# Three operator blocks on one Trainium2 core: blocks closed without a GpSimd drain, the residual's return behind the barrier, batch 0 of the convolution in halves

## The chip, the cores and the metric

The kernel is one program on one core of a Trainium2 chip (trn2). The metric is the device time of one execution in microseconds. An execution under the hardware profiler gives the trace; its own time is told beside its span.

The engines are PE (TensorE, matrix products; PEld is its weight load), DVE (VectorE), ACT (ScalarE), POOL (GpSimd) and SP (SyncE, which issues DMAs). A "q" behind a name (POOLq) is the queue, or sequencer, of that engine: it handles waits, branches, drains and DMA issues. `L1209` is line 1209 of the kernel before.

## The reference

Four residual layers on x of 4 x 1024 tokens of 128 channels, all in float32:

```python
x = x + attn_a(layernorm(x))      # 16 heads, softmax over covariance terms
x = x + ffn(layernorm(x))         # 8 experts, top 2, SwiGLU of width 256
x = x + attn_b(layernorm(x))      # convolution, then a recurrence over tokens
x = x + ffn(layernorm(x))
```

The part of `attn_b` that the change touches:

```python
def _depthwise_conv_silu(x, w, n):
    pad = K // 2                  # K = 4 taps for each channel
    y = conv(x.T, w, padding=(pad, pad), groups=channels)
    return silu(y[..., :n]).T
q = l2norm(_depthwise_conv_silu(silu(x @ Wq.T + bq), conv_q, n))
k = l2norm(_depthwise_conv_silu(silu(x @ Wk.T + bk), conv_k, n))
v = _depthwise_conv_silu(silu(x @ Wv.T + bv), conv_v, n)
```

## The kernel before

The residual x stays in SBUF as 32 tiles (`NT`) of 128 tokens by 128 channels, 8 (`TB`) to a batch, four batches. The program is a row of blocks, one for each phase: projections for the first attention, attention, its output projection, mixture of experts (`moe`), convolution (`project_conv`), the solve and scan of the recurrence, its output (`delta_out`), and `moe` again. In a block each engine runs a queue of its own, written out by hand, and engines wait on semaphores for one another. `Mem.block` opens a block. On leaving it, every engine issues a drain and all meet at a barrier; then `Mem.clear` opens and closes a second, small block in which SyncE clears the phase's semaphores, with a second barrier. In the trace the drains and barrier waits bear the line at which the block's phase began (L857 for the output projection, L1004 for `moe`, L1574 for the convolution) or L104 for the clearing block.

In `moe` the first four tiles (`ND`) never leave SBUF: they are computed for all experts and added to x by VectorE. In the first layer VectorE also takes their statistics. The other 28 tiles (`NS`) are stored to DRAM (`rows_and_out`) at the start; their rows are sorted by pairs of experts, computed in 83 passes, and GpSimd adds each finished tile of `y` to its rows in DRAM with an indirect DMA that accumulates (L1209), addressed by `ids`. Each is counted by `s_back`. In the first layer SyncE then waits for all of them and loads tiles 4 to 31 of x back, in four DMAs, one for each batch (L1159, semaphores `s_home`), still inside the block.

In `project_conv` the order for a batch of 1024 tokens is: VectorE's statistics of the loaded tiles (`stats`), spreads and scales for the layer norm (`spreads`, `scales`, with ScalarE's root between them), in two groups (batch 0, and batches 1 to 3); ScalarE normalises the eight tiles (L1686); TensorE turns them (L1640) into two PSUM banks of 512 tokens; VectorE copies these (L1776); TensorE projects to k, q and v (L1647) in halves of 512; ScalarE applies bias and SiLU into `u` (L1695); VectorE convolves a channel group over the whole batch (`convolve`: one multiply L1783, three multiply-adds L1785, each over 1024 columns); ScalarE applies the second SiLU (L1707) and squares (L1711). At the end TensorE sums the squares with one-column products (L1660). For batch 0 nothing starts before all eight tiles are there. The batch after is turned and projected between the second and third channel of the batch before.

## Time and profile before

| what | value |
|---|---|
| median of 3 runs | 1746.7 us (1745.49 to 1747.85) |
| profiled execution, its own time | 1750.86 us |
| profiled execution, its span | 1749.1 us (1749.13) |
| busy: PE, DVE, ACT, POOL | 82%, 81%, 58%, 21% |
| first attention, about 67 to 803 us | 736 us |
| convolution block, 1014.3 to 1097.4 us | 83.1 us |
| each `moe` block | 186.2 us |

Span and rows are of the profiled execution. Start times are in microseconds from the span's start. The granted clock is TensorE's, as a share of full speed. An engine is busy only while it computes: waits, branches, drains and DMA issues of the queues aren't counted.

### The profile page before, as it was taken

To read this page: it belongs to the slowest core of one execution; us is meant where nothing else is said; L and a number is where in the kernel's file an instruction comes from. 1 tells how busy PE (TensorE), PEld (TensorE's weight loads), DVE (VectorE), ACT (ScalarE), POOL (GpSimd) and SP (SyncE) were. 2 spreads that over 40 slices of the span, in tenths; PEclk is the share of its full clock that TensorE was granted. 3 is DMA by queue.
4 is the path that set the end of the run, shared out by engine and by line. 5 is a ranking of instruction groups with operands and counts; after the bars stand their busy time and mean duration, and the time that the engine had idled before them with its cause. 6 is when DMAs were issued, how large, how long until landed. Compare 5 with 4: busy or idle time off the path is not lost. (4 is left out here: it accounts for less than half of the span.)

```text
span 1749.1 us, 43064 instructions
## 1 busy us (share of the span) xinstructions
PE 1426.2 (82%) x16319; PEld 860.8 (49%) x16328; DVE 1418.6 (81%) x2716; ACT 1013.6 (58%) x2113; POOL 358.6 (21%) x498
## 2 busy tenths in 40 slices
PE   6699999999999999998899959882510039969997
PEld 3135555555555555546589926641100014435997
DVE  8788899899999999953756578799999989986564
ACT  6268888888888888885556667512542210024564
POOL 7600000000000000000513500000000016555045
PEclk9689999999999999999899977796575569989999
DMA  5421111111111110002121237126224110011222
GB/s 143 142 63 34 33 33 34 34 33 33 34 33 33 34 33 3 4 3 94 56 63 16 27 106 170 42 49 156 64 49 118 43 53 0 1 43 45 59 21 25
DMA packets 88285, 90.00 MB, mean 51 GB/s; under 512 B 20592, under 2 KB 71728, under 8 KB 87568
## 3 DMA queue, kind: packets, MB, share of 16 engines
q1 hardware_dynamic: 73696, 77.20, 17.4%
q0 software_dynamic: 9856, 7.81, 3.0%
q8 instruction: 132, 2.16, 0.5%
q10 hardware_dynamic: 4528, 2.23, 0.5%
q14 instruction: 73, 0.60, 0.1%
HBM read 46.42 MB, written 29.77 MB: 44 GB/s over the span
## 5 line engine op out<-in xcount | busy, mean ns | idle before, releaser
L823 DVE TENSOR_REDUCE att_negmax<-att_ps_max 128x1 f32<-128x1024 f32 x512 | 621.4, 1223 | 75.0 <-PE att_ps_max L691 46.4
L811 ACT ACTIVATE att_probs<-att_ps_prob 128x512 f32<-128x512 f32 x1024 | 556.3, 595 | 136.2 <-PE att_ps_prob L708 132.9
L691 PE MATMUL att_ps_max<-av_k_op,av_q_op 81*32 81x512 bf16 x4096 | 415.5, 394 | 10.9 <-PEq L104 7.3
L708 PE MATMUL att_ps_prob<-av_q_op,av_k_op 99*32 99x512 bf16 x4096 | 409.4, 382 | 3.0 <-DMA av_q_op<-att_nm_parts 1.4
L725 PE MATMUL att_ps_acc<-att_probs,att_vq 128*32 128x256 f32 x4096 | 314.6, 379 | 0.0
L1272 PE MATMUL moe_moe_ps_up<-moe_moe_xgT,moe_moe_wbuf 128*128 x1328 | 178.4, 278 | 0.0
L691 PEld LDWEIGHTS att_ps_max<-av_k_op,av_q_op 81*32 81x32 bf16 x4096 | 114.7, 97 | 129.4 <-DVE att_negmax L823 28.2
L708 PEld LDWEIGHTS att_ps_prob<-av_q_op,av_k_op 99*32 99x32 bf16 x4096 | 108.9, 95 | 140.3 <-ACT att_probs L811 80.0
L725 PEld LDWEIGHTS att_ps_acc<-att_probs,att_vq 128*32 128x32 f32 x4096 | 132.4, 111 | 78.9 <-issue 0.5
L1272 PEld LDWEIGHTS moe_moe_ps_up<-moe_moe_xgT,moe_moe_wbuf 128*128 128x128 f32 x1328 | 164.5, 195 | 0.3 <-issue 0.2
L2519 PE MATMUL out_ps_k<-b_slots 128*128 128x512 bf16 x60 | 23.7, 396 | 148.5 <-PEq L104 141.2
L620 POOL CAST att_nm_parts<-att_nm_rows 16x128 bf16<-16x128 f32 x32 | 9.1, 283 | 629.5 <-ACT att_nm_rows L792 629.5
L2504 POOL TENSOR_TENSOR out_qS<-b_q,out_St 128x1024 f32<-128x1024 f32 x31 | 72.9, 2352 | 283.0 <-DVE out_St L2619 283.0
L2371 ACT ACTIVATE b_slots<-solve_state,solve_decay 128x32 f32<-128x32 f32 x128 | 45.0, 351 | 137.3 <-DVE solve_state L2355 137.3
L1349 ACT ACTIVATE moe_moe_gate<-moe_moe_ps_up 128x256 f32<-128x256 f32 x166 | 63.8, 384 | 91.3 <-PE moe_moe_ps_up L1272 91.3
L1542 DVE SCALAR_TENSOR_TENSOR moe_moe_y<-moe_moe_ps_y,moe_moe_xs,moe_moe_y 128x128 f32 x166 | 58.3, 351 | 57.9 <-issue 54.0
L1341 ACT ACTIVATE moe_moe_wbuf<-all_w_all 128x512 f32 x166 | 103.3, 622 | 0.5 <-issue 0.3
L1282 PE MATMUL moe_moe_ps_y<-all_w_all,moe_moe_hT 128*128 x664 | 101.7, 276 | 1.5 <-DVE moe_moe_y L1542 1.3
L1533 DVE TENSOR_TENSOR moe_moe_hT<-moe_moe_gate,moe_moe_ps_up 128x256 f32<-128x256 f32 x166 | 69.9, 421 | 39.2 <-PE moe_moe_ps_y L1282 31.8
L1282 PEld LDWEIGHTS moe_moe_ps_y<-all_w_all,moe_moe_hT 128*128 128x128 f32 x664 | 87.5, 192 | 2.5 <-issue 2.5
L2519 PEld LDWEIGHTS out_ps_k<-b_slots 128*128 128x128 bf16 x64 | 6.6, 103 | 159.5 <-issue 147.3
L2619 DVE TENSOR_TENSOR_SCAN out_St<-b_a,out_ps_k 128x1024 f32<-128x1024 f32 x31 | 70.9, 2287 | 1.1
(342 smaller groups left out, 2086.3 us busy)
## 6 DMA issues: line engine op xcount, KB each, us to landing
av_k_op<-terms_k SPq DMA_DIRECT2D x48, 216.0 KB
av_q_op<-terms_q SPq DMA_DIRECT2D x144, 72.0 KB
solve_dec_and_windows<-b_k_lane SPq DMA_DIRECT2D x16, 256.0 KB, 4.3
solve_dec_and_windows<-solve_Xw SPq DMA_DIRECT2D x16, 256.0 KB, 3.7
terms_q<-qkv_parts_q SPq DMA_DIRECT2D x8, 384.0 KB, 3.1
terms_k<-qkv_parts_k SPq DMA_DIRECT2D x8, 384.0 KB, 3.4
all_w_all<-in_f_w SPq DMA_DIRECT2D x24, 128.0 KB, 2.5
all_x<-in_a_x ACTq DMA_DIRECT2D x4, 512.0 KB, 7.5
```

Source lines behind the costliest of these rows:

```text
L691: mm = pe.matmul(ps_max[c * STRIP:(c + 1) * STRIP, n % 2, k * CH:(k + 1) * CH], q_op[s][0:R_ALL, qt // CT, h, at:at + STRIP], k_op[s][0:R_ ...
L708: mm = pe.matmul(ps_prob[c * STRIP:(c + 1) * STRIP, j % 2, :], k_op[s][0:R_END, h, at:at + STRIP], q_op[s][0:R_END, half, h, :], start=Tru ...
L725: mm = pe.matmul(ps_acc[half][32 * h:32 * h + 32, cols], vq[:, s % 2, kt, VW * h:VW * h + 32], probs[:, (GH * v + h) % PROBS, cols], start ...
L811: act.activation(probs[:, j % PROBS, :], ps_prob[:, j % 2, :], ACT.Exp).then_inc(s_exp, 1)
L823: dve.tensor_reduce(negmax[:, w % 2, a:a + 1], ps_max[:, n % 2, :], AX.X, ALU.max, negate=True).then_inc(s_maxed, 1)
L1272: mm = pe.matmul(ps_up[n % 3][:, i * P:(i + 1) * P], wbuf[:, n % 3, i * P:(i + 1) * P], xgT[:, bass.ds(row, P)], start=True, stop=True)
L1282: mm = pe.matmul(ps_y[n % 2][:, 0:P], hT[:, n % 3, i * P:(i + 1) * P], wall[:, bass.ds(at0 + (2 * F + i * P), P)], start=(i == 0), stop=(i ...
L1341: act.activation(wbuf[:, n % 3, :], wall[:, bass.ds(at0, 2 * F)], ACT.Copy).then_inc(s_wb, 1)
L1349: act.activation(gate[:, n % 3, :], ps_up[n % 3][:, 0:F], ACT.Silu).then_inc(s_silu, 1)
L1533: dve.tensor_tensor(hT[:, n % 3, :], gate[:, n % 3, :], ps_up[n % 3][:, F:2 * F], ALU.mult).then_inc(s_h, 1)
L2504: pool.tensor_tensor(qS[:, e % 2, :], q[:, b * S:(b + 1) * S], St[:, e % 2, :], ALU.mult).then_inc(s_qS, 1)
L2619: dve.tensor_tensor_scan(St[:, e % 2, :], a[:, tok], ps_k[e % 2][:, :], 0.0, ALU.mult, ALU.add).then_inc(s_S, 1)
```

## The change

Both blocks of a phase, the phase's own and the one that clears its semaphores, are opened with `no_gpsimd_drain=True`: on leaving, GpSimd issues no drain before it goes to the barrier; the other engines still do. In the first `moe` SyncE no longer waits for `s_back` and no longer loads x back. Both now stand at the head of SyncE's queue in `project_conv`, ahead of the load of the output bias. `y` and `ids`, which the scatters still read when the next block begins, are allocated last. In the last layer SyncE waits for `s_back` as before.

In `project_conv` the groups of the layer norm become three: the four tiles that stayed in SBUF, the other four of batch 0, and batches 1 to 3. Batch 0 is normalised, turned, projected, activated and convolved in two halves. A half is 511 (`FIRST`) or 513 columns, since the taps reach one column ahead. ScalarE's root for the third group now stands between the SiLUs of the two halves.

```diff
     def block(self):
         self.ctx.callback(self.clear)
-        return self.ctx.enter_context(self.nc.Block())
+        return self.ctx.enter_context(self.nc.Block(no_gpsimd_drain=True))
     def clear(self):
         numbers = sorted(s.num for s in self.used)
-        with self.nc.Block() as block:
+        with self.nc.Block(no_gpsimd_drain=True) as block:
...
-            sp.wait_ge(s_back, landed)
             if not norm_next:
+                sp.wait_ge(s_back, landed)
                 sp.wait_ge(s_dout, 16)
-            if norm_next:
-                for b in range(B):
-                    some = slice(max(ND, b * TB), (b + 1) * TB)
-                    sp.dma_start(g.x[:, some, :], resid_tiles[:, some, :]).then_inc(g.s_home[b], 16)
...
-        groups = [slice(0, TB), slice(TB, NT)]
+        groups = [slice(0, ND), slice(ND, TB), slice(TB, NT)]
+        stats_of = [0, 1, B]
+        FIRST = CH - (K - 1 - LEFT)
...
+            def project_half(i):
+                pe.wait_ge(s_xnT, i + 1)
+                for w in range(3):
+                    wait_used(pe, s_got, 3 * i + w - 2)
+                    pe.matmul(ps[w][:, :], g.wT[:, 4 + CHANNELS[w], :], xnT[:, i, :],
+                              start=True, stop=True).then_inc(s_mm, 1)
...
-            turn(0)
-            project(0)
+            for i in range(HB):
+                turn(0, i)
+                project_half(i)
             gates(0)
...
+            def silu_half(w, i):
+                act.wait_ge(s_mm, 3 * i + w + 1)
+                act.activation(u[:, w, LEFT + i * CH:LEFT + (i + 1) * CH], ps[w][:, :],
+                               ACT.Silu, bias=g.bias_qkv[:, CHANNELS[w]:CHANNELS[w] + 1]).then_inc(s_got, 1)
...
             act.wait_ge(s_ln, 1)
-            normalise(0)
+            normalise(0, 0)
             roots(1)
             act.wait_ge(s_pad, 2)
             for w in range(3):
-                first_silu(0, w)
+                silu_half(w, 0)
+            act.wait_ge(s_ln, 2)
+            normalise(0, 1)
+            roots(2)
+            for w in range(3):
+                silu_half(w, 1)
...
+            def convolve_half(w, i):
+                dve.wait_ge(s_got, 3 * i + w + 1)
+                if i == 0:
+                    convolve(w, 0, FIRST).then_inc(s_first, 1)
+                else:
+                    dve.wait_ge(s_first, w + 1)
+                    convolve(w, FIRST, S).then_inc(s_y[w], 1)
...
             dve.memset(eps[:, :], LN_EPS).then_inc(s_eps, 1)
-            stats(0)
             spreads(0)
             scales(0)
+            take_turned(0, 0)
+            stats(0)
+            spreads(1)
             stats(1)
+            scales(1)
             stats(2)
-            take_turned(0)
             stats(3)
-            spreads(1)
-            scales(1)
+            spreads(2)
+            convolve_half(0, 0)
+            take_turned(0, 1)
+            scales(2)
+            convolve_half(1, 0)
+            convolve_half(2, 0)
             def body(b, last):
-                convolve(b, 0)
-                convolve(b, 1)
-                if not last:
-                    take_turned(b + 1)
-                convolve(b, 2)
+                for w in range(3):
+                    if w == 2 and not last:
+                        for i in range(HB):
+                            take_turned(b + 1, i)
+                    if b:
+                        convolve_batch(b, w)
+                    else:
+                        convolve_half(w, 1)
...
+            sp.wait_ge(g.s_back, 16 * NS)
+            resid_tiles = scr.xd.rearrange("(p t) c -> p t c", p=P)
+            for b in range(B):
+                some = slice(max(ND, b * TB), (b + 1) * TB)
+                sp.dma_start(g.x[:, some, :], resid_tiles[:, some, :]).then_inc(g.s_home[b], 16)
             sp.dma_start(g.bo[:, :], ins["b_bo"].rearrange("(o c) -> o c", o=1).to_broadcast([P, P])
                          ).then_inc(g.s_bias, 16)
```

## Rows read from the trace of the kernel before

**Rows 1.** Windows: stretch, length, busy time of each engine, granted clock, DMA.

```profile
1014.30:1097.40 83.10, 66.58 (x224) 39.48 (x224) 67.38 (x100) 58.16 (x91) 0.21 (x2) 0.73 0.60 147
```

**Rows 2.** Line 1004, 1000 to 1016 us: duration ns min/median/max, first and last start us.

```profile
L1004 DVEq DRAIN  x1: 360/360/360, 1006.6 to 1006.6; - x1
L1004 POOLq DRAIN  x1: 6717/6717/6717, 1006.9 to 1006.9; - x1
L1004 SPq DRAIN  x1: 122/122/122, 1012.5 to 1012.5; - x1
```

**Rows 3.** Timeline of POOL, last scatter of the first experts: start, us, instruction [idle before].

```profile
1007.44 1.56 POOL L1209 DMA_INDIRECT rows_and_out<-moe_moe_y,moe_moe_ids  x1 [0.30 <-issue]
```

**Rows 4.** Line 1004, 1740 to 1750 us, the end of the program.

```profile
L1004 POOLq DRAIN  x1: 6701/6701/6701, 1741.7 to 1741.7; - x1
...
L1004 SPq DRAIN  x1: 7/7/7, 1745.6 to 1745.6; - x1
```

**Rows 5.** Line 857, the end of the output projection's block.

```profile
L857 DVEq DRAIN  x1: 440/440/440, 827.1 to 827.1; - x1
```

**Rows 6.** Timeline at 828 us, the first experts' first instruction.

```profile
828.07 0.33 SPq L1142 DMA_DIRECT2D rows_and_out<-all_x  x1
```

**Rows 7.** Line 1159, the four loads of x: issue ns, first and last start.

```profile
L1159 SPq DMA_DIRECT2D all_x<-rows_and_out x4: 333/432/433, 1010.7 to 1012.0; - x4
...
DMA to landing us min/median/max: 2.9/5.4/7.2
```

**Rows 8.** Line 1159, the second and third of the four loads alone.

```profile
DMA to landing us min/median/max: 4.4/5.4/6.4
```

**Rows 9.** Timeline of DVE in the convolution block, batch 0 and the start of batch 1.

```profile
1016.73 3.18 DVE L119 BATCH_NORM_STATS2 all_stats<-all_x 128x6 f32<-128x128 f32 x16
1019.83 0.67 DVE L1776 COPY conv_xnT<-conv_ps_x 128x512 f32<-128x512 f32 x1
...
1023.52 0.20 DVE L1757 TENSOR_TENSOR conv_msum<-all_stats 128x24 f32<-128x24 f32 x1
...
1025.10 0.18 DVE L1769 SCALAR_TENSOR_TENSOR all_nmr<-conv_msum,all_rstd 128x24 f32<-128x24 f32 x1
...
1031.97 0.75 DVE L1783 TENSOR_SCALAR conv_y<-conv_u,all_conv 128x1024 f32<-128x1024 f32 x1
1032.75 3.92 DVE L1785 SCALAR_TENSOR_TENSOR conv_y<-conv_u,all_conv,conv_y 128x1024 f32<-128x1024 f32 x3
1036.60 1.28 DVE L1776 COPY conv_xnT<-conv_ps_x 128x512 f32<-128x512 f32 x2
...
1042.48 0.75 DVE L1783 TENSOR_SCALAR conv_y<-conv_u,all_conv 128x1024 f32<-128x1024 f32 x1
```

**Rows 10.** Groups by shape, DVE: count, busy us, mean ns, idle before.

```profile
L1542 DVE SCALAR_TENSOR_TENSOR moe_moe_y<-moe_moe_ps_y,moe_moe_xs,moe_moe_y 128x128 f32 x166 | 58.3, 351 | 57.9 <-issue 54.0 <-PE moe_moe_ps_y L1282 2.9 <-DVE moe_moe_y L1542 0.9
...
L2290 DVE SCALAR_TENSOR_TENSOR solve_whole<-solve_whole,b_ab_lane 128x512 f32<-128x512 f32 x1 | 0.7, 692 | 0.0
```

**Rows 11.** Timeline of ACT in the convolution block.

```profile
1014.33 1.28 ACT L1719 ACT_TABLE_LOAD   x1 [10.19 <-PEq L104]
...
1024.75 1.28 ACT L1695 ACT_TABLE_LOAD   x1
...
1040.11 0.69 ACT L1695 ACTIVATE conv_u<-conv_ps,all_bias_qkv 128x512 f32<-128x512 f32 x1 [1.25 <-PE conv_ps L1647]
1041.75 0.69 ACT L1695 ACTIVATE conv_u<-conv_ps,all_bias_qkv 128x512 f32<-128x512 f32 x1 [0.96 <-PE conv_ps L1647]
```

**Rows 12.** Timeline of PE in the convolution block, the one-column products.

```profile
1062.27 3.73 PE L1660 MATMUL conv_ps_s<-all_ones,conv_sq 128*128 128x1 f32 x32
...
1078.34 18.20 PE L1660 MATMUL conv_ps_s<-all_ones,conv_sq 128*128 128x1 f32 x96
```

**Rows 13.** Windows on either side of 1081.05 us; the third figure from the end is the granted clock.

```profile
1077.70:1081.05 3.35, 3.35 (x27) 2.71 (x25) 3.24 (x4) 2.26 (x3) 0.00 (x0) 1.00 0.57 234
1081.05:1084.50 3.45, 3.45 (x19) 3.45 (x18) 3.38 (x4) 1.51 (x2) 0.00 (x0) 0.50 0.77 134
```

More of the change, by code:

```diff
@@ L1059, in moe @@
         slot = m.sb("slot", [P, NS], mybir.dt.uint32)
-        ids = m.sb("ids", [P, NS, 2], mybir.dt.uint32)
         xs = m.sb("xs", [P, NS, ROW])
@@ L1071, in moe @@
         y_d = m.sb("y_d", [P, ND, P])
+        y = m.sb("y", [P, NS * P])
+        ids = m.sb("ids", [P, NS, 2], mybir.dt.uint32)
         ps_p = m.ps("ps_p", [P, CH])
@@ L1634, in _, with turn @@
         def _(pe):
[L1635 to L1641 removed]
+            def turn(b, i):
+                pe.wait_ge(s_xn[i], b + 1)
+                wait_used(pe, s_xnT, HB * (b - 1) + i + 1)
+                for t in range(CT):
+                    mm = pe.transpose(ps_x[i][:, t * P:(t + 1) * P], xn[:, i, t, :], g.ident[:, :])
+                mm.then_inc(s_turn[i], 1)
+            def project_half(i):
[4 more added lines that the diff above has]
+                              start=True, stop=True).then_inc(s_mm, 1)
             def project(b):
@@ L1680, in _, with normalise @@
         def _(act):
-            def normalise(b):
-                for i in range(HB):
-                    wait_used(act, s_turn[i], b)
-                    for t in range(CT):
-                        tile = b * TB + i * CT + t
-                        ins = act.activation(xn[:, i, t, :], g.x[:, bass.ds(tile, 1), :], ACT.Identity,
-                                             bias=g.nmr[:, bass.ds(tile, 1)], scale=g.rstd[:, bass.ds(tile, 1)])
-                    ins.then_inc(s_xn[i], 1)
+            def normalise(b, i):
+                wait_used(act, s_turn[i], b)
+                for t in range(CT):
+                    tile = b * TB + i * CT + t
+                    ins = act.activation(xn[:, i, t, :], g.x[:, bass.ds(tile, 1), :], ACT.Identity,
+                                         bias=g.nmr[:, bass.ds(tile, 1)], scale=g.rstd[:, bass.ds(tile, 1)])
+                ins.then_inc(s_xn[i], 1)
+            def silu_half(w, i):
+                act.wait_ge(s_mm, 3 * i + w + 1)
+                act.activation(u[:, w, LEFT + i * CH:LEFT + (i + 1) * CH], ps[w][:, :],
+                               ACT.Silu, bias=g.bias_qkv[:, CHANNELS[w]:CHANNELS[w] + 1]).then_inc(s_got, 1)
             def first_silu(b, w):
@@ L1725, in _ @@
             for w in range(3):
-                first_silu(0, w)
+                silu_half(w, 0)
[4 more added lines that the diff above has]
+                silu_half(w, 1)
             def body(b, last):
                 if not last:
-                    act.wait_ge(s_ln, 2)
-                    normalise(b + 1)
+                    act.wait_ge(s_ln, 3)
+                    for i in range(HB):
+                        normalise(b + 1, i)
                 gates(b)
@@ L1770, in scales, with take_turned, convolve @@
                                          op0=ALU.mult, op1=ALU.mult).then_inc(s_ln, 1)
-            def take_turned(b):
-                for i in range(HB):
-                    dve.wait_ge(s_turn[i], b + 1)
-                    wait_used(dve, s_gmm, HB * b)
-                    dve.tensor_copy(xnT[:, i, :], ps_x[i][:, :]).then_inc(s_xnT, 1)
-            def convolve(b, w):
-                dve.wait_ge(s_got, UNITS * b + HB * (w + 1))
-                wait_used(dve, s_z[w], b)
-                taps = Count(dve, s_tap, (K - 1) * (3 * b + w))
+            def take_turned(b, i):
+                dve.wait_ge(s_turn[i], b + 1)
+                wait_used(dve, s_gmm, HB * b)
+                dve.tensor_copy(xnT[:, i, :], ps_x[i][:, :]).then_inc(s_xnT, 1)
+            taps = Count(dve, s_tap)
+            def convolve(w, at, end):
                 by = g.conv[:, CHANNELS[w], :]
-                taps.done(dve.tensor_scalar(y[:, w, :], u[:, w, 0:S], by[:, 0:1], None, ALU.mult))
+                taps.done(dve.tensor_scalar(y[:, w, at:end], u[:, w, at:end], by[:, 0:1], None, ALU.mult))
                 for j in range(1, K):
-                    ins = dve.scalar_tensor_tensor(out=y[:, w, :], in0=u[:, w, j:j + S],
-                                                   scalar=by[:, j:j + 1], in1=y[:, w, :],
+                    ins = dve.scalar_tensor_tensor(out=y[:, w, at:end], in0=u[:, w, at + j:end + j],
+                                                   scalar=by[:, j:j + 1], in1=y[:, w, at:end],
                                                    op0=ALU.mult, op1=ALU.add)
```

21 lines of the change are left out of this document (9 added, 12 removed).

## The prediction

> **What bounds the kernel now.** I read the stages first (busy time of each engine by stretch), then the two places where the change acts: the end of each mixture-of-experts block, and the first 30 us of the convolution block. The convolution stage lasts 83.1 us, with VectorE busy for 67.4 of them, ScalarE for 58.2 and TensorE at a mean granted clock of 0.73 (1.00 is its upper level, 2.4 GHz, 0.50 its lower, 1.2) [rows 1]. From there I went to the instructions of the line that closes the block (the waits of the queues), and to the three engines' timelines.
>
> At the end of the first expert block every engine issues a drain and waits at a barrier. VectorE's drain is over at 1006.6 + 0.36 = 1007.0. SyncE's runs at 1012.5 to 1012.6, because SyncE waits for the scatters and then issues four loads. GpSimd's starts at 1006.9 and takes 6.717 us, to 1013.6: it ends last, and the convolution block starts only at 1014.33 [rows 2, 11]. Two more things are to be seen. The last scatter itself runs from 1007.44 to 1009.00 [rows 3], so the drain goes on 4.6 us after it. And the drain is recorded as started 0.5 us before that scatter: GpSimd's queue runs ahead of its work, so without a drain it stands at the barrier at 1006.9.
>
> At the end of the program it is the same: SyncE, which has waited for the last scatter to land, is ready at 1745.6, GpSimd's drain ends at 1741.7 + 6.7 = 1748.4, the program at 1749.1 [rows 4]. Where GpSimd was idle, nothing is to be had: between the output projection and the first expert block, VectorE's drain ends at 827.1 + 0.44 = 827.5 and the next block's first DMA is issued at 828.07 [rows 5, 6]. That 0.6 us is the price of two barriers, and no long GpSimd drain is in it.
>
> In the convolution stage VectorE sets the pace: one channel of a batch (one multiply, three multiply-adds over 1024 columns) takes 1036.60 - 1031.97 = 4.63 us, and batch 1 starts at 1042.48 [rows 9]. From there the later batches run in VectorE's time. So the question for this stage is one number: when does VectorE start batch 1?
>
> **Part 1, the end of the program.** Without GpSimd's drain the last barrier waits for SyncE. The gain is 1748.4 - 1745.6 = 2.8 us [rows 4]. Its bounds: the full 2.8, or only the 0.7 us between the drain's end and the span's end, if what GpSimd does after its last scatter has to be over before the program counts as finished. I take 2.8, since the profiled run's own time (1750.86) is only 1.73 over its span (1749.13).
>
> **Part 2, the start of the convolution block.** SyncE's wait for the scatters and its four loads move behind the barrier, and GpSimd's drain is gone. Last at the barrier is then VectorE at 1007.0, and with 0.6 for two barriers [rows 5, 6] the block starts at 1007.6 instead of 1014.33, 6.7 us earlier. If the barrier had to wait for the last scatter's own end (1009.00), it would be 1009.6. The loads themselves don't move: SyncE still issues them from 1010.70 on, and they land 2.9, 4.4, 6.4 and 7.2 us after their issue [rows 7, 8], that is at about 1013.6, 1015.5, 1018.0 and 1019.2. The load of the output bias goes behind them in SyncE's queue and is wanted much later. The batch-0 loads were hidden before behind the drain; now they are what VectorE waits for.
>
> **Part 3, the new order in batch 0, step by step.** The head of the chain stays: table load, root, scales, four normalised tiles, four transposes, VectorE's copy. In the trace of before that copy starts at 1019.83 and takes 0.67, so it is over 6.2 us after the block's start [rows 9, 11]. Here it is some 0.25 less, because no statistics of loaded tiles stand ahead of the root: 5.9, or 1013.5. VectorE idles for about 3 us of that, from its scales to its copy. Then it has the first loaded tiles: four statistics at 3.18 / 16 = 0.2 each and small operations, 1015.3. Eight statistics from 1015.5 (second load) to 1017.2, two small ones, then it waits for the third load at 1018.0. Sixteen statistics, 3.2, to 1021.2. Spreads of the last group: its seven small operations with the root between them take 1023.52 to 1025.28, of which I give 0.9 to the spreads and 0.5 to the scales [rows 9]: 1022.1.
>
> A half convolution is what the trace doesn't have. A multiply-add over 1024 columns is 1.285, of 128 columns 0.351, one of 512 (in another stage) 0.692 [rows 9, 10]. By the line through the first two, 512 columns take 0.75. So 0.69 to 0.75, I take 0.71; the multiply, 0.75 at full width, I put at 0.48 (between its half, 0.38, and 0.52 by the same rule). A half is 0.48 + 3 x 0.71 + 0.04 of gaps = 2.65 (2.45 to 2.8), two are 5.3 instead of 4.63, so six of them cost 2.0 us more of VectorE than three whole channels (0.8 to 2.9).
>
> From 1022.1: one half to 1024.75, the copy of the second turned half 0.7 to 1025.45, scales 0.5 to 1025.95, four halves, 10.6, to 1036.55. There the copies for batch 1 begin; before, they began at 1036.60 [rows 9]. So the whole of the 6.7 us has gone by then: about 3 us into waiting for the transposes and 1 into waiting for the loads, 2.0 into the halves (1.7 by here), the rest into small operations and a first group of its own.
>
> Behind the copies VectorE has only 1.2 + 2.65 of its own work, to 1040.4, instead of 1.2 + 4.65. But batch 1 also needs TensorE's first two products and two activations of ScalarE. Before, these came at 1040.11 and 1041.75, each after ScalarE had waited for TensorE, and were over at 1042.44, at the granted clock of half [rows 11]. That chain starts where it did, so batch 1 starts at about 1042.4 against 1042.48. With TensorE at full clock there, the products would take half of the 1.64 us between those two activations, and it is about 1041.6. I take -0.3 for the stage, with bounds of -1.5 (full clock, halves at 2.5) and +1.5 (halves at 2.8, or the block starting at 1009.6, which alone would end the statistics at 1023.5 instead of 1022.1).
>
> ScalarE gets two more table loads (root, then back) of 1.28 each [rows 11]. They stand before the activations of the second halves. The first of these ends at about 1029.1: copy over at 1025.45, product 1.64, load 1.28, activation 0.69. VectorE asks for it at 1031.2, so the loads are hidden with 2 us to spare. Here a rule of the Trainium skill speaks against the change: "ScalarE: Activation LUTs", section "What ACT_TABLE_LOAD costs", puts every switch to another set at about 2.66 us, the load and a drain behind it. In this trace the load starts at 1024.75 and takes 1.28 with the first activation right behind, so the trace doesn't show the second half. By the page, ScalarE would be 2.8 us later, the second activation for batch 1 would end near 1042.8, and the stage would lose 0.4 instead of gaining 0.3.
>
> **Part 4, the end of the convolution stage.** The stage ends with 96 one-column products of TensorE for the norms, 18.20 us from 1078.34 [rows 12]. Until 1081.05 the granted clock is 1.00, behind it 0.50 [rows 13]. An earlier 32 of these products took 3.73, 0.12 each; at that rate 23 of the 96 were done by 1081.05, and the other 73 took 15.5, 0.21 each. They move with the chain before them, so part 3 carries over. But how long the full clock lasts into them isn't settled by the program: all at half would be 20.4 (+2.2), a full-clock stretch two and a half times as long as these 2.7 us some 15 (-3.3). Moving y and ids to the end of the allocation issues nothing; it costs nothing.
>
> **Sum.** The runs shown have a median of 1746.7 (1745.5 to 1747.9); the profiled one is 4.2 over it, so I carry differences: -2.8 - 0.3 = -3.1, which is 1747.8 against the profiled run's own 1750.86, and **1743.6** against the median.
>
> **The rivals.**
> A, the sum above: 1743.6, by itself 1741.8 to 1746.0.
> B, the end isn't shortened: GpSimd's work after its last scatter must be over anyway. Only 0.7 is gained there: 1746.7 - 0.3 - 0.7 = 1745.7. For it: the same 4.6 us after the last scatter in both places, which looks like work of GpSimd's own and not of the drain. Against: the small distance of time and span. The Trainium skill points this way ("Runtime: NRT & Kernel Launch", section "The ~15µs preamble/postamble breakdown": a barrier behind the kernel waits for all engines); no row here shows it.
> C, the other side: without a drain instruction the barrier is held all the same, because GpSimd's queue can't pass its own unfinished scatters. The block then starts at 1014.3 as before, but with the new order, which with all loads landed needs 5.9 to the first copy, 7.9 for 28 statistics and the small operations, and 1042.4 - 1022.1 = 20.3 from there to batch 1: 34.1 us, instead of 28.15. The stage loses 5.9, the end gains nothing: 1752.6. This decides from a block start later than 1008.4 on for the stage, 1011.2 with the gain of the end. Against it: the drain was issued before the last scatter ran [rows 2, 3]. This is also the case in which the change doesn't do what it says.
> D, the clock: earlier and denser work keeps TensorE at full clock at the start of batch 1 (-0.8) and longer in the 96 products (-2 to -3): 1740.2. For it: batch 0's first products now start 8 us earlier (1013.5 instead of about 1022). Against: in the new order TensorE waits before the second halves' products and again before batch 1's, and before the change batch 1's first products, behind such a wait, were 1.64 us apart, at half clock.
>
> **How the numbers follow.** A 0.50, B 0.20, C 0.10, D 0.20. The forecast is A's. The range reaches to D's and over B's, and leaves C out: 1740.0 to 1747.8. 0.2% is 3.5 us, about what a measurement of this kernel can tell from no change, so faster means under 1743.2: D, and somewhat under half of A: 0.42. Slower means over 1750.2: C, 0.09. The rest, 0.49, is no difference.
>
> **What would show it.** Right: the convolution block starts at 1007.6; the first copy of a turned half near 1013; VectorE idle for some 3 us before it and until about 1018 for a load; half multiply-adds at 0.69 to 0.75; batch 1 within a microsecond of its place before; span end less than 1 us after SyncE's last wait. Wrong: a block start after 1009.6 (C), a time that falls less than the span does (B), halves over 0.8, batch 1 later than 1044, or ScalarE late with the second halves.

## The result and the profile after

The changed kernel takes 1749.5 us (median of 20 runs), the kernel before 1746.8 (20 runs beside it): a ratio of 1.0015, 95% interval 1.0008 to 1.0022. That is 2.7 us slower, where the prediction said 3.1 faster. The profiled execution has a span of 1750.3 us and a time of 1751.93, so time and span lie 1.6 apart, as before (1.7). The two profiled executions differ by 1.1 us in time (1750.86 and 1751.93) and not by 2.7: the one of before lies 4.1 over its median, the one of after 2.5.

| | before | after |
|---|---|---|
| median, us | 1746.8 | 1749.5 |
| profiled span, us | 1749.1 | 1750.3 |
| convolution block starts | 1014.33 | 1007.66 |
| batch 1 starts | 1042.48 | 1041.51 |
| last channel of batch 3 starts | 1081.94 | 1083.22 |
| scan's first multiply | 1203.29 | 1203.27 |
| last scatter of the program starts | 1742.22 | 1745.90 |

I compared the traces from the two places of the change outwards. The line that closes a block, at the end of the first experts (engine, instruction, duration in ns, start in us), answers to [rows 2]:

```profile
L1004 POOLq EVENT_SEMAPHORE  x2: 17/17/17, 1007.0 to 1007.0; - x2
...
L1004 DVEq DRAIN  x1: 375/375/375, 1006.5 to 1006.5; - x1
L1004 SPq EVENT_SEMAPHORE  x1: 17/17/17, 1007.1 to 1007.1; - x1
```

GpSimd's drain is gone, VectorE's is the last one, and the barrier is passed at 1007.1. The chain of batch 0 on VectorE (start, us, instruction, idle before it), against [rows 9]:

```profile
1007.74 0.06 DVE L1823 MEMSET conv_eps<- 128x1 f32 x1 [0.92 <-PEq L104]
...
1012.64 0.69 DVE L1791 COPY conv_xnT<-conv_ps_x 128x512 f32<-128x512 f32 x1 [2.89 <-PE conv_ps_x L1638]
1013.73 0.87 DVE L119 BATCH_NORM_STATS2 all_stats<-all_x 128x6 f32<-128x128 f32 x4 [0.39 <-DMA all_x<-rows_and_out]
...
1017.19 3.19 DVE L119 BATCH_NORM_STATS2 all_stats<-all_x 128x6 f32<-128x128 f32 x16
...
1021.20 0.48 DVE L1797 TENSOR_SCALAR conv_y<-conv_u,all_conv 128x511 f32<-128x511 f32 x1
1021.71 2.32 DVE L1799 SCALAR_TENSOR_TENSOR conv_y<-conv_u,all_conv,conv_y 128x511 f32<-128x511 f32 x3
...
1036.02 1.28 DVE L1791 COPY conv_xnT<-conv_ps_x 128x512 f32<-128x512 f32 x2
...
1041.51 0.75 DVE L1797 TENSOR_SCALAR conv_y<-conv_u,all_conv 128x1024 f32<-128x1024 f32 x1 [1.45 <-ACT conv_u L1705]
```

VectorE waits 2.9 us for the transposes and 0.4 for the first load; a half takes 2.76 us from start to start (1027.74 - 1024.98 in the same timeline); the copies for batch 1 come at 1036.0, and batch 1 starts 0.97 us earlier than before.

By the end of the stage this has turned round. The next windows (stretch, length, busy time of PE, PEld, DVE, ACT, POOL, then the granted clock, DMA share and GB/s) are of the first 32 one-column products, after:

```profile
1061.87:1064.12 2.25, 2.25 (x21) 2.25 (x21) 2.18 (x3) 2.25 (x7) 0.00 (x0) 1.00 0.63 257
1064.12:1068.70 4.58, 4.52 (x22) 4.11 (x21) 2.56 (x4) 3.63 (x5) 0.00 (x0) 0.50 0.69 115
```

and before, where the clock stayed full beyond them:

```profile
1062.27:1066.93 4.66, 4.66 (x41) 4.42 (x40) 4.55 (x5) 4.63 (x10) 0.00 (x0) 1.00 0.53 148
```

The timeline of TensorE has these products and the transposes for batch 3 behind them, after (before: 3.73 us for the products [rows 12], 1.07 for the transposes):

```profile
1061.87 4.96 PE L1665 MATMUL conv_ps_s<-all_ones,conv_sq 128*128 128x1 f32 x32
1066.69 1.95 PE L1638 MATMUL conv_ps_x<-all_ident,conv_xn 128*128 128x128 f32 x8
```

VectorE then waits for the transposes, which it didn't before, and batch 3 is 1.3 us late:

```profile
1067.82 0.69 DVE L1791 COPY conv_xnT<-conv_ps_x 128x512 f32<-128x512 f32 x1 [1.82 <-PE conv_ps_x L1638]
```

In the solve stage that goes too. Full clock lasts from 1108.5 beyond 1132, where before it was 0.87 from 1118.6 on (windows of after, then of before):

```profile
1118.60:1132.30 13.70, 10.04 (x44) 7.04 (x45) 13.20 (x18) 8.12 (x9) 0.00 (x0) 1.00 0.00 1
```

```profile
1118.60:1132.30 13.70, 11.33 (x43) 7.82 (x44) 11.51 (x17) 6.58 (x7) 0.00 (x0) 0.87 0.01 1
```

The scan starts at 1203.27 against 1203.29. So up to here the profiled executions are level, and the whole 3.7 us by which the last scatter is late arise in the scan: from its first multiply to the end of its last reduction it lasts 217.5 us before and 221.3 after. The waits of VectorE from 1196 to 1426 us (total, times, longest), before:

```profile
DVE b_slots L2337 <- issue: 5.7, 2, 3.0
```

and after, where line 2378 is that same multiply and 2385 the reduction behind it:

```profile
DVE b_slots L2378 <- issue: 5.5, 2, 2.8
DVE b_slots L2385 <- issue: 3.8, 2, 2.0
```

"issue" means that the engine waited for nothing that the profile shows. The place is the jump back of the scan's loop (line 65 in the helper that repeats a body; the body is 419 instructions, once ahead of the loop and three times in it). After:

```profile
1308.80 0.51 DVE L2396 TENSOR_REDUCE solve_state<-b_slots 128x16 f32<-128x144 f32 x2
1312.09 0.49 DVE L2378 TENSOR_TENSOR b_slots<-solve_state,solve_dec_and_windows 128x128 f32<-128x128 f32 x2 [2.78 <-issue]
1314.38 0.51 DVE L2385 TENSOR_REDUCE b_slots<-b_slots 128x16 f32<-128x144 f32 x2 [1.79 <-issue]
```

Before, the same place has the first of these stalls alone:

```profile
1311.88 0.49 DVE L2337 TENSOR_TENSOR b_slots<-solve_state,solve_dec_and_windows 128x128 f32<-128x128 f32 x2 [2.79 <-issue]
1312.29 0.51 DVE L2344 TENSOR_REDUCE b_slots<-b_slots 128x16 f32<-128x144 f32 x2
```

Between 1306 and 1318 us the queue that brings instructions moved four packets after, and two before; over the whole program it has 73 packets with 0.60 MB before, some 8.2 KB each. This is after:

```profile
q14 instruction: 4, 0.03, 1.0%
```

In the trace VectorE and its queue have 1807 records ahead of the scan's first multiply, where they had 1775. Of these 32 more, the halves and the third group add 22 in the convolution block, and each of the ten block ends closed without the drain adds one (e4 below, with nothing but these, has 1785). My theory 1: a jump back leaves the piece of code at hand, so a first piece must be fetched (2.8 us); in the changed kernel the loop's head lies a few instructions ahead of a piece's border, so that the next piece is wanted before it is there. The border itself is in no row, and how many packets make a piece isn't shown (the expectation of e1 takes one); the runs below test the theory by moving the loop.

The end of the program did what was predicted. The last scatter (1745.90, 1.55 us) is over 2.85 us ahead of the span's end, where it was 5.36 (1749.13 - 1742.22 - 1.55).

### The profile page after: what moved, and what is told of

Its sections match the earlier page's. It is cut to its first block and busy times, and to the rows that moved or that the text cites. A ratio compares the mean times of both kernels' runs of the same rounds, so it can differ in the third digit from the quotient of the medians.

```text
span 1750.3 us, 43146 instructions
## 1 busy us (share of the span) xinstructions
PE 1426.5 (82%) x16328; PEld 851.5 (49%) x16328; DVE 1423.1 (81%) x2735; ACT 1015.6 (58%) x2116; POOL 358.4 (20%) x498
## 5 line engine op out<-in xcount | busy, mean ns | idle before, releaser
L691 PE MATMUL att_ps_max<-av_k_op,av_q_op 81*32 81x512 bf16 x4096 | 410.8, 394 | 12.7 <-PEq L104 9.1
L708 PE MATMUL att_ps_prob<-av_q_op,av_k_op 99*32 99x512 bf16 x4096 | 404.5, 382 | 2.5 <-DMA av_q_op<-att_nm_parts 0.8
L691 PEld LDWEIGHTS att_ps_max<-av_k_op,av_q_op 81*32 81x32 bf16 x4096 | 110.3, 97 | 135.5 <-DVE att_negmax L823 28.3
L725 PEld LDWEIGHTS att_ps_acc<-att_probs,att_vq 128*32 128x32 f32 x4096 | 127.5, 111 | 82.3 <-issue 0.5
L1538 DVE SCALAR_TENSOR_TENSOR moe_moe_y<-moe_moe_ps_y,moe_moe_xs,moe_moe_y 128x128 f32 x166 | 58.3, 351 | 58.2 <-issue 54.5
```

The lines of the kernel that those rows point to most:

```text
L691: mm = pe.matmul(ps_max[c * STRIP:(c + 1) * STRIP, n % 2, k * CH:(k + 1) * CH], q_op[s][0:R_ALL, qt // CT, h, at:at + STRIP], k_op[s][0:R_ ...
L708: mm = pe.matmul(ps_prob[c * STRIP:(c + 1) * STRIP, j % 2, :], k_op[s][0:R_END, h, at:at + STRIP], q_op[s][0:R_END, half, h, :], start=Tru ...
L725: mm = pe.matmul(ps_acc[half][32 * h:32 * h + 32, cols], vq[:, s % 2, kt, VW * h:VW * h + 32], probs[:, (GH * v + h) % PROBS, cols], start ...
```

## Experiments

Each ratio is to the kernel before, run beside the kernels of the same group on the same chip, with its 95% interval. The groups are e1 to e4, e5 to e8, e9 to e12, e13 to e16, and e17 and e18; between groups the ratios compare better than the medians. An interval of 0.0009 to either side is 1.6 us.

**e1, e2, e11: the place of the loop.** The edit is a filler in VectorE's idle time ahead of the copy of the norm sums, with n = 10 in the changed kernel, 32 and 24 in the kernel before.

```diff
+        filler = m.sb("filler", [1, n])
...
+            for i in range(n):
+                dve.memset(filler[:, i:i + 1], 0.0)
             take_sums()
```

> The changed kernel with ten more VectorE instructions (memsets of one element each, on a tile of their own) where VectorE idles for 9.9 us before it copies the norm sums at the end of the convolution stage. Theory 1 (place of the loop's code): in the changed kernel the scan loop of VectorE begins 32 instructions later in VectorE's program than before, a few instructions ahead of the end of an 8192-byte piece, so that at each jump back a second piece is missed at once (two stalls of 1.9 us, 3.8 in all). Ten more instructions bring the loop's head over that border: the two stalls behind the first reductions are gone, only the two of 2.8 us at the jump stay, and the time falls from 1749.5 by 3.8 to 1745.6. Theory 2 (the new order of the convolution stage, or the clock behind it, costs the 2.7 us): the time stays at 1749.5, and the stalls stay or move.

1745.0 us, 0.9999 (0.9990 to 1.0008); the changed kernel without filler has 1.0015, which is 2.8 us more (3.7 by the medians, each against its own kernel before). The second stall is gone; the waits in the scan are those of before:

```profile
DVE b_slots L2381 <- issue: 5.6, 2, 2.8
```

> The kernel before with 32 such memsets in the same place and nothing else, so that the scan loop's first instruction has the number in VectorE's program that it has in the changed kernel. Theory 1: a second stall of 1.8 to 2.0 us appears at each of the two jumps back, 3.8 us in all: 1746.8 + 3.8 = 1750.6. Theory 2: the memsets are hidden in the idle time and nothing happens: 1746.8.

1749.7 us, 1.0020 (1.0011 to 1.0029): 3.65 us slower, with no other change to the kernel before than 32 instructions that lie in idle time. The scan lasts 221.1 us in its trace, 3.6 more than before. The second stall is there:

```profile
DVE b_slots L2340 <- issue: 5.8, 2, 3.0
DVE b_slots L2347 <- issue: 3.2, 2, 1.6
```

> The kernel before with 24 memsets in VectorE's idle time at the end of the convolution stage, eight fewer than in e2_before_filler32, so that eight more instructions of the loop stand ahead of the border. The scan runs 13 instructions in 1.62 us (0.125 each), so eight more give the second piece 1.0 us more time: a second stall at each jump of 1.6 - 1.0 = 0.6 to 2.0 - 1.0 = 1.0 us, behind a later instruction than in e2. If the second stall were a fixed cost of crossing a border, it would be 1.6 to 2.0 as in e2.

One execution, 1746.0 us. The second stall has moved one step of the scan further on and is 0.48 us instead of 1.61:

```profile
1308.24 0.49 DVE L2340 TENSOR_TENSOR b_slots<-solve_state,solve_dec_and_windows 128x128 f32<-128x128 f32 x2 [2.80 <-issue]
1310.46 0.49 DVE L2340 TENSOR_TENSOR b_slots<-solve_state,solve_dec_and_windows 128x128 f32<-128x128 f32 x2 [0.48 <-issue]
```

Eight more instructions ahead of the border took 1.1 us from it, where 1.0 was expected: it behaves not like a fixed cost of a border but like the rest of a fetch that the instructions ahead don't cover. Taken together, with 0, 10, 24, 32 and 42 instructions more ahead of the loop than before, the second stall is 0, 0, 0.48, 1.6 to 2.0 and 0 us (before; e4; e11; e2 and the changed kernel; e1). Theory 2 falls for these 3.7 us. The Trainium skill ("Runtime: NRT & Kernel Launch", section "Instruction fetch mechanics") says that a taken branch whose target isn't at hand waits for a fetch, and that crossing from one block of code to the next is mostly hidden. The traces agree with the first part (2.8 us at each jump), and with the second except right behind a jump, where crossing cost 1.6 to 2.0 us.

**e3: the end of the program alone.**

```diff
-        return self.ctx.enter_context(self.nc.Block())
+        return self.ctx.enter_context(self.nc.Block(no_gpsimd_drain=self.phase == "moe2_moe"))
```

(The block that clears the semaphores has the same edit, here and below.)

> The kernel before, with GpSimd's drain left out only where the second expert block closes, at the end of the program. Case A: the span ends right behind SyncE's last wait, as in the changed kernel (2.85 us from the last scatter's end to the span's end, instead of 5.32), and the measured time falls by the same 2.5: 1744.3. Case B (GpSimd's work after its scatter has to be over before the program counts as finished): the span falls by 2.5, the time by 0.7 or less: 1746.1 or more, and the distance of time and span grows from 1.7 to about 3.5.

1743.1 us, 0.9986 (0.9977 to 0.9995): 2.9 us faster, and the profiled time (1743.76) is 1.8 over the span (1742.0). Last scatter and end of the block:

```profile
1737.73 1.55 POOL L1209 DMA_INDIRECT out_x<-moe_moe_y,moe_moe_ids  x1 [0.30 <-issue]
```

```profile
L1004 SPq DRAIN  x1: 7/7/7, 1741.1 to 1741.1; - x1
```

Case A; the time follows the span.

**e4: no drains, old order.** The same edit with `no_gpsimd_drain=True` throughout.

> The kernel before with all blocks closed without GpSimd's drain, and SyncE still waiting for the scatters and issuing its four loads before the barrier; old order in the convolution stage. VectorE's scan loop begins 10 instructions later than before, with some 27 left to the border of the piece by my count: no second stall. The convolution block then waits for SyncE (1012.6) and starts at 1013.2 instead of 1014.3, with the old order batch 1 starts 1.1 earlier, and the end of the program gains 2.5. If the stage's gain reaches the end: 1746.8 - 2.5 - 1.1 = 1743.2. If it is lost in the stages between, as the comparison of the two traces says of the changed kernel (1.4 late at 1097, level at 1164): 1744.3.

1745.4 us, 0.9994 (0.9984 to 1.0004): 2.2 us over e3, with no second stall in the scan; the two intervals overlap. Its convolution block started at 1013.1 as expected. Of the two expectations the first (1743.2, which is 0.9979) lies outside the interval, the second (1744.3, 0.9986) just inside it.

**e5 and e12: the loop written out.** e3's edit, and

```diff
-            repeat(dve, NW // 2, body)
+            for i in range(NW // 2):
+                body(i)
```

> The kernel before without GpSimd's drain at the end of the program (as e3_last_block) and with the four iterations of VectorE's scan loop written out, so that VectorE never jumps back. If a stall comes from the jump itself, which always leaves the piece at hand (theory 1 for the 2.8 us too), both stalls of 2.8 us behind the branch are gone: 1746.0 - 2.9 - 5.6 = 1737.5. If the scan is then held by ScalarE or a load, less of it arrives (1738 to 1743). If the stalls come from the amount of code that has to be fetched in the stage, they stay, and the time is that of e3_last_block, 1743.1.

> The kernel of e5_last_block_unrolled once more, as the base for e9 and e10 on the same chip: e5's five runs gave 1736.2 with an interval of 0.9933 to 0.9959 against the kernel before. Expected is the same ratio, within that interval, and again no stall behind a jump in the scan.

1736.2 us, 0.9946 (0.9933 to 0.9959), and 1735.8, 0.9935 (0.9921 to 0.9948). Against e3 that is 7 us or more, over the 5.6 of the two stalls; the first one's interval takes in the 5.6. In the traces the scan itself gives 5.2: it lasts 217.4 us in e3 and 212.2 in e5 and e12, and what is beyond that isn't shown to come from the loop. No stall of over 0.3 us behind "issue" is left in the scan of e5:

```profile
DVE b_slots L2337 <- DMA b_slots<-b_v_lane: 3.1, 1, 3.1
DVE b_slots L2344 <- ACT b_slots L2440: 0.3, 1, 0.3
DVE solve_state L2355 <- issue: 0.3, 1, 0.3
```

**e6, e7, e8: what the new order is worth,** all with the loop written out, so that the code's place plays no part. e6 is the changed kernel with that edit alone. e7 takes the halves out of it:

```diff
             def convolve_batch(b, w):
-                dve.wait_ge(s_got, UNITS * b + HB * (w + 1))
-                dve.wait_ge(s_z[w], b)
+                dve.wait_ge(s_got, UNITS * b + HB * (w + 1) if b else 3 + w + 1)
+                wait_used(dve, s_z[w], b)
...
-            convolve_half(0, 0)
             take_turned(0, 1)
             scales(2)
-            convolve_half(1, 0)
-            convolve_half(2, 0)
...
-                    if b:
-                        convolve_batch(b, w)
-                    else:
-                        convolve_half(w, 1)
+                    convolve_batch(b, w)
```

e8 has the whole convolution function of before, with the wait and the four loads of the changed kernel at the head of SyncE's part; all else is as in e6.

> The changed kernel with the four iterations of VectorE's scan loop written out and nothing else. Theory 1: all four stalls (3.8 + 5.6 us) are gone and the time no longer depends on where the code lies: 1749.5 - 9.4 = 1740.1, from the filler run 1745.0 - 5.6 = 1739.4. With the convolution stage's new order worth nothing at the end of the program, it would equal e5_last_block_unrolled (1737.5); if the new order and the missing drains cost something of their own, which e1 and e4 against e3 make possible (1745.0 and 1745.4 against 1743.1), it is 1.5 to 2.5 us over it.

> The kernel of e6_after_unrolled with batch 0 convolved in whole channels, behind the copy of the second turned half and the last scales; its new start and its order of statistics stay. VectorE then waits for the first activation of the second half, some 4 us (copy over at 1022, product 1.6, table load 1.3, activation 0.7), and has 4.66 us a channel instead of 2 x 2.76: batch 0 takes 2.6 us less of VectorE, and batch 1 starts within 1 us of where it does with the halves (1041.5). So the halves buy nothing and cost nothing that the end sees: the time is that of e6 within 1. If the halves are what costs the changed kernel its gain, it is 2 us below e6; if they are what saves it, 3 us above.

> The kernel of e6_after_unrolled with the convolution stage of before (its groups, its order, whole channels), still without GpSimd's drains and with SyncE's wait and four loads at the head of the convolution block. The block starts at 1007.6, but VectorE's first statistics wait for the first load at 1013.7: the first copy of a turned half at about 1018.5 instead of 1019.8, batch 1 at 1041.2 instead of 1042.5. By the prediction's reckoning this is as good as the new order (batch 1 at 1041.5): the time is that of e6 within 1. If the new order were worth the 6.7 us by which the block starts earlier, this kernel would be 5 us slower.

e6 1738.05, 0.9963 (0.9949 to 0.9977); e7 1740.4, 0.9970 (0.9958 to 0.9982); e8 1738.3, 0.9955 (0.9941 to 0.9968). By their intervals the three can't be told apart; e7's median is 2.3 over e6's, where 1 at most was expected. In their traces batch 1 starts 34.5, 32.6 and 34.0 us behind the block's start. The first wait of e8's VectorE shows where the early start goes in the old order:

```profile
1007.66 0.06 DVE L1792 MEMSET conv_eps<- 128x1 f32 x1 [0.92 <-PEq L104]
1013.62 0.87 DVE L119 BATCH_NORM_STATS2 all_stats<-all_x 128x6 f32<-128x128 f32 x4 [5.90 <-DMA all_x<-rows_and_out]
```

So the order is not worth the 6.7 us of the earlier start: with the new one they go into the waits and halves shown above, with the old one into the first load. And e6 is 2 us over e5 and e12, though it has all that the change was to gain; its interval overlaps e5's and only just misses e12's.

**e9, e10: does the stage's start reach the end?** e9 is e4 with the loop written out. e10 is e5 with the stage delayed:

```diff
             dve.memset(eps[:, :], LN_EPS).then_inc(s_eps, 1)
+            for w in range(3):
+                dve.memset(y[:, w, :], 0.0)
             stats(0)
```

> The kernel before with its scan loop written out and every block closed without GpSimd's drain; old loads, old order. Against e5_last_block_unrolled (only the last block without the drain) it has one difference that the end may see: the convolution block starts some 1.0 us earlier, at 1013.1. In e4 against e3 the same difference came out at +2.2 us. If missing drains cost something of their own, this kernel is 2 us slower than e5 (1738.2 against 1736.2); if e4's was the scatter of the clock, it is within 1 us of e5, and if the stage's start reaches the end, 1.0 faster (1735.2).

> The kernel of e5_last_block_unrolled with three memsets of 128x1024 on VectorE ahead of the convolution stage's first statistics (some 0.9 us each, from 0.112 us for 128x64 and 0.059 for 128x1), so that the whole stage runs about 2.8 us later. Theory P (what the stage gains or loses passes to the end): the time is 2.8 over e5. Theory Q (the granted clock of the stages behind it takes up the difference, as the two traces showed: 1.4 us late at 1097, level at 1204): the scan starts less than 1 us later and the time is within 1.5 of e5.

e9 1739.0, 0.9958 (0.9942 to 0.9974); e10 1738.7, 0.9959 (0.9945 to 0.9973). e9 is 3.2 us over e12, beside which it ran, as if missing drains cost something, but the intervals overlap. The delay was 3.2 us in e10's trace, and its time is 2.9 over e12's, as theory P has it, but the intervals of e10 and both e5 and e12 overlap. In e10's trace 61.4 us pass from the block's start to batch 3 (58.3 in e12's), then 103.1 from the copy of the sums to the scan's first multiply (105.0 in e12's): there the solve stage gave 1.9 back. Both theories keep something, and these runs don't decide between them.

**e13 to e18: which missing drain costs something.** All but e16 are e5 with more phases in the edit of e3: e13 the first three blocks, e14 the first expert block, e15 convolution, solve and output, e17 convolution alone, e18 output alone. e16 is e6 with the drains back everywhere but behind the expert blocks.

For e15 the line is:

```diff
+        return self.ctx.enter_context(self.nc.Block(no_gpsimd_drain=self.phase in ("conv", "solve", "out", "moe2_moe")))
```

> The kernel of e5_last_block_unrolled, with GpSimd's drain left out also where the first three blocks close (projections, attention, output projection), before the first expert block. The base is 1736.0 (1736.2 and 1735.8, 0.9935 to 0.9946 of the kernel before). If missing drains cost something in the first half of the program, this kernel is 2 us slower, 0.9958; if the cost sits in the stages behind the first expert block, it is at the base.

> The kernel of e5_last_block_unrolled, with GpSimd's drain left out also where the first expert block closes. The convolution block starts 1.0 us earlier. If the stage's earlier start is what costs (the granted clock then falls otherwise in the batches), this kernel is 2 to 3 us slower than 1736.0; if the stage's gain reaches the end, it is 1.0 faster; if neither, at 1736.0.

> The kernel of e5_last_block_unrolled, with GpSimd's drain left out also where the convolution, solve and output blocks close. At two of these borders the output's first wait came 0.1 us later in the kernels without drains (107.6 and 107.8 us from the start of the output stage to the second expert block, 34.7 and 34.8 behind the scan). By these rows it costs 0.2 us: 1736.2. If the 2 us lie in these blocks, 1738.

> The changed kernel with the scan loop written out (as e6_after_unrolled), and GpSimd's drain back in all blocks except behind the two expert blocks, so that both parts of the change that were to gain (start of the convolution stage, end of the program) stay. If the missing drains elsewhere cost the 2 us, it is at 1736.0 or below, by the stage's 0.3 to 1.0 (1735.0 to 1736.0); if the new order or the earlier start costs them, it stays at e6's 1738.05 (0.9963).

> The kernel of e5_last_block_unrolled, with GpSimd's drain left out also where the convolution block closes, and nowhere else inside. GpSimd has had nothing to do there for some 70 us, so its drain can hold nobody: by that 1736.0, 0.9940. If this border carries the 3 us of e15, 1739, 0.9958 or more.

> The same with the output block alone, behind which the second expert block starts. In the kernels without drains the stretch from the output stage's first operation to the second expert block is 0.2 us longer (107.7 to 107.8 against 107.55): 1736.2, 0.9941. If this border carries the 3 us of e15, 1739, 0.9958 or more.

| run | us | ratio | interval |
|---|---|---|---|
| e13 | 1735.8 | 0.9951 | 0.9937 to 0.9964 |
| e14 | 1734.8 | 0.9938 | 0.9924 to 0.9951 |
| e15 | 1739.2 | 0.9966 | 0.9954 to 0.9978 |
| e16 | 1739.4 | 0.9959 | 0.9945 to 0.9973 |
| e17 | 1737.0 | 0.9951 | 0.9938 to 0.9963 |
| e18 | 1738.4 | 0.9954 | 0.9941 to 0.9966 |

e15's interval lies apart from those of e12 and e14, though not from that of e5, which is the same program as e12: without the drains of the three middle blocks the kernel was some 3 to 4 us slower than with them. The other runs point the same way. All have the loop written out: the five kernels without these drains (e6 to e9 and e15, two of them with the new order as well) have ratios of 0.9955 to 0.9970, and the four with these drains and the old order (e5, e12, e13, e14) 0.9935 to 0.9951. e17 and e18 lie between and name no border. Stage by stage e15's trace shows no step of that size: from the output stage's start to the second experts 107.8 us against 107.6, from the scan's end to the output's first multiply 34.82 against 34.71 (from the start of the scan's last reduction to the multiply by `out_u`). e16 has the drains of these blocks and is still 4.7 us over e14, from which it differs in the convolution function and in the place of the loads; their intervals touch (0.9945 and 0.9951). So both the middle drains and the new order are under suspicion, and neither is settled. An earlier start by itself cost nothing in e14, as far as 0.13% goes; but there the block starts only some 1 us earlier, not 6.7.

Two things on record say why such differences are hard to place. Within one kernel the slower executions are mostly those with a lower mean granted clock over the whole program: e16 took 1735.4 and 1736.0 us at 0.899 and 1739.4 to 1741.4 at 0.895 to 0.897, and e12 1734.4 us at 0.900 and 1740.7 at 0.897. And stages whose code is equal differ from trace to trace: the convolution block starts at 1013.0 in e18's and at 1015.0 in e15's, though the two kernels are the same up to there. Whether a missing drain or the new order moves the clock, or only the chance of an execution does, is not shown.

e14 has the lowest median, though its interval overlaps those of e5, e12 and e13: 1734.8 us, 0.6% under the kernel before and, by the ratios, some 13 us under the changed one, with the old order, drains left out behind the two expert blocks, and the scan written out.

## Why the prediction was wrong

**The sum** was -2.8 - 0.3 = -3.1 and came out at +2.7. By the medians of the runs it is -2.9 (end of the program, e3) + 3.7 (loop's code, e2) + 1.9 (e1 against e3). Each of these has an interval of 1.6 us or more to either side, so it is chance that they close to a tenth, and how much of the 1.9 is noise isn't known: the intervals of e1 and e3 overlap.

**What failed first** is a term that the sum left out. Part 3 priced the added VectorE instructions by their time in batch 0 alone, and Part 1 and Part 2 priced the missing drains by the waits they end; no term asked what a changed number of instructions does to the code behind them, so that it stood at nothing without a reason. The 32 added ones moved the scan's loop, which starts some 200 us behind the convolution block's start, to a place where each jump back costs 1.9 us more. The rows for it were in the profile of before: two stalls of 2.8 us on "issue", in the engine that sets the pace there, at the start of a loop's body. The Trainium skill's section named under e11 would have led there as well. No rival had this mechanism; C, the one for slower, asked for a late block start, which didn't come.

**Part 1** was right: 2.8 predicted, 2.9 measured in the time (0.9 to 4.0 by the interval of the ratio) and 2.5 in the span. Rival B (0.7) is refuted by e3: it asked that time and span move some 3.5 us apart, and they are 1.7 to 1.8 apart in all eleven executions. The rule of the Trainium skill named there ("Runtime: NRT & Kernel Launch", "The ~15µs preamble/postamble breakdown") concerns a barrier behind the kernel; here the time followed the span.

**Part 2** was right: 1007.6 predicted, 1007.66 seen. Rival C is refuted by the same row: GpSimd stands at the barrier at 1007.0, before its last scatter has even begun:

```profile
1007.38 1.56 POOL L1205 DMA_INDIRECT rows_and_out<-moe_moe_y,moe_moe_ids  x1 [0.30 <-DVEq L104]
```

**Part 3** held nearly to the row: first copy over at 1013.3 (1013.5), first statistics at 1013.7, spreads over at about 1021.2 (1022.1; the wait for the third load didn't come, as the statistics of batches 2 and 3 started at 1017.2 with their data there), a half at 2.76 (2.65, inside 2.45 to 2.8), copies for batch 1 at 1036.0 (1036.55), batch 1 0.97 us earlier (0.3, inside -1.5 to +1.5). That the copies come out within 0.5 us is luck in part: the missing wait (0.9 us less) and the longer halves (five of them, 0.5 more) cancel. And the clock had a share in batch 1's start: TensorE's granted clock was 0.65 from 1037.4 to 1041.5, against 0.50 from 1038.0 to 1042.5 before, so this bit of rival D came true. ScalarE's extra table loads are hidden, as forecast:

```profile
1020.37 1.28 ACT L1725 ACT_TABLE_LOAD   x1
1021.67 0.31 ACT L1725 ACTIVATE conv_std<-conv_var,conv_eps 128x24 f32<-128x24 f32 x1
1022.00 1.28 ACT L1697 ACT_TABLE_LOAD   x1
1026.80 0.69 ACT L1697 ACTIVATE conv_u<-conv_ps,all_bias_qkv 128x512 f32<-128x512 f32 x1 [3.52 <-PE conv_ps L1645]
```

ScalarE waits 3.5 us for TensorE behind the second load, more than the 2.8 us that two extra drains would add. The first activation starts 0.02 us behind its load (1021.67 against 1021.65), so a drain as the Trainium skill has it ("ScalarE: Activation LUTs", "What ACT_TABLE_LOAD costs") is not to be seen here, and the +0.4 by it did not arise.

**Part 4** failed in a step as well: "They move with the chain before them, so part 3 carries over." Batch 1 started 0.97 us earlier and the end of the stage was 1.4 late. In the profiled execution the clock fell at 1064.1, within the 32 products, where before it held beyond 1066.9; that cost 1.2 us there and 0.9 in the transposes. Rival D had the clock as a gain and as a matter of batch 1's start and of the last 96 products; it fell the other way, in batch 2, and the 96 products took 18.7 us instead of 18.2. But this needn't come from the change: e5 and e12, the same program, have 60.5 and 58.3 us from the block's start to batch 3. In the two profiled executions the solve stage took the difference back whole. One trace shows where an execution's clock fell, and not what a change does to it.

**Open** are the 1.9 us beside the two settled terms, with the ends that e15 and e16 give. The two profiled executions don't show them: their spans differ by 1.1 us, which is the scan's 3.7 less some 2.5 at the program's end.

## What to carry to other kernels

When an edit adds or removes instructions of an engine, look behind it for hardware loops of that engine: a stall on "issue" at the start of a body is the fetch of its code, and its size depends on how many instructions stand ahead of the next piece, so an edit far away can add two thirds to it (2.8 us became 4.7 here). A filler in idle time tells in one run whether this is at work; writing a loop of a few iterations out removed it altogether here, 5.2 us of the scan and some 7 of the time for one edit. A drain that runs on after the last scatter is worth leaving out where the block is followed by nothing that needs it, at the end of the program above all; where it held nobody, leaving it out gained nothing here and may have cost something.

## What the runs showed of the hardware

A jump back of VectorE cost 2.8 to 3.0 us before the first instruction of the body, and 1.6 to 2.0 more where the next piece of code was wanted a few instructions later; with eight more instructions ahead of it the second stall was 0.48. A memset of 128x1024 on VectorE took 0.91 us. GpSimd's queue passes a barrier with its own indirect scatter still outstanding (at 1007.0, the scatter runs from 1007.38), and the drain, where there is one, takes 6.7 us and ends 4.6 us after that scatter's end. Between the copy of the norm sums and the scan's first multiply lay 103.0 to 106.7 us in the traces of kernels whose code is equal there (e13, and before), and 105.0 and 106.7 in two executions of one program (e12, e5): more than the 0.3 that the new order of the convolution stage was to gain.
